# Stacked halves for the scores of a 32-head attention, and turns of two phases written out

**Profiler page.** One profiled execution on the slowest core, in us unless ns is written; L12 is line 12 of the kernel. 1 busy time (PEld: TensorE's weight loads), 2 busy tenths in 40 slices (PEclk: granted clock), 3 DMA queues, 4 the chain that ended last, 5 costly groups with the idle time before them and its releaser, 6 DMA issues.

```text
span 1784.1 us, 20534 instructions
## 1 busy us (share of the span) xinstructions
PE 1415.7 (79%) x6680; PEld 988.1 (55%) x6680; DVE 1125.3 (63%) x2692; ACT 544.9 (31%) x1311; POOL 331.9 (19%) x278
## 2 busy tenths in 40 slices
PE   3388873888737887478869999998878796986998
PEld 2155551556415654256558888884442535455887
DVE  6875648755487545866367777784372625436777
ACT  2244431544215432263322322321212121121322
POOL 1020010200112001110054454420010101005441
PEclk9699995999859997699979999998989898997999
DMA  9300000000000000000081111110000000000110
GB/s 307 107 7 0 1 1 0 6 0 0 1 0 6 0 0 1 0 0 0 0 216 48 50 44 47 32 44 1 7 0 6 0 0 6 0 0 27 45 35 24
DMA packets 59356, 47.62 MB, mean 27 GB/s; under 512 B 6896, under 2 KB 56464, under 8 KB 58672
## 3 DMA queue, kind: packets, MB, share of 16 engines
q1 hardware_dynamic: 59312, 47.16, 8.8%
HBM read 46.09 MB, written 1.05 MB: 26 GB/s over the span
## 4 chain that ended last, share of the span: by engine, by line
PE 60%; issue 18%; DVE 16%; ACT 3%; POOL 2%; DMA 0%; DVEq 0%; SPq 0%; POOLq 0%
PE bank L673 41%; PE bank L849 5%; PE bank L1002 4%; PE bank L1009 3%; PE bank L987 3%; ACT pairs L1076 2%; POOL pairs L611 2%; PE bank L834 1%; DVE pairs L1564 1%; DVE pairs L1339 1%; DVE pairs L1345 1%; DVE pairs L1338 1%; PE bank L698 1%; DVE pairs L1576 1%; DVE pairs L1468 1%
## 5 line engine op out<-in xcount | busy, mean ns | idle before, releaser
L673 PE MATMUL bank<-parts 128*128 128x512 f32 (+1 forms) x2400 | 427.5, 341 | 19.2 <-DVE arena L1690 13.4
L673 PEld LDWEIGHTS bank<-parts 128*128 128x128 f32 x2400 | 375.5, 193 | 71.0 <-DVE arena L1690 14.2
L1076 ACT ACTIVATE pairs<-bank 128x512 f32<-128x512 f32 (+4 forms) x280 | 149.9, 553 | 550.6 <-PE bank L673 210.7
L611 POOL TENSOR_TENSOR pairs<-pairs,neg_half 128x1 f32<-128x1 f32 x104 | 61.8, 594 | 1138.6 <-DVE pairs L1346 1138.6
L673 PE MATMUL bank<-arena,pairs 128*128 128x512 f32 (+3 forms) x640 | 225.3, 503 | 30.6 <-ACT pairs L1076 21.6
L673 PE MATMUL bank<-pairs 128*128 128x128 f32 (+1 forms) x704 | 175.7, 393 | 15.4 <-ACT pairs L1076 10.6
L673 PEld LDWEIGHTS bank<-arena,pairs 128*128 128x128 f32 (+1 forms) x640 | 112.3, 182 | 122.4 <-issue 72.3
L1722 DVE SCALAR_TENSOR_TENSOR x_sb<-bank,arena,x_sb 128x256 f32<-128x256 f32 x400 | 165.9, 478 | 21.1 <-PE bank L673 19.7
L849 PE MATMUL bank<-arena,pairs 128*128 128x256 f32 x512 | 121.4, 386 | 18.8 <-ACT pairs L1076 18.8
L579 POOL TENSOR_TENSOR parts<-arena,ones 128x768 fp32r<-128x768 f32 x50 | 93.4, 1869 | 199.3 <-PE bank L673 192.1
L673 PEld LDWEIGHTS bank<-pairs 128*128 128x128 f32 x704 | 103.7, 211 | 45.8 <-issue 31.1
(11 more groups left out here) (171 smaller groups left out, 1783.8 us busy)
## 6 DMA issues: line engine op xcount, KB each, us to landing
arena<-L_ffn_weg SPq DMA_DIRECT2D x32, 128.0 KB, 2.2
arena<-L_ffn_weu SPq DMA_DIRECT2D x32, 128.0 KB, 2.3
arena<-L_ffn_wed SPq DMA_DIRECT2D x32, 128.0 KB, 2.3
arena<-L_ffn_W SPq DMA_DIRECT2D x2, 1024.0 KB, 5.9
arena<-ctx SPq DMA_DIRECT2D x16, 128.0 KB, 2.2
arena<-L_xattn_Wq SPq DMA_DIRECT2D x1, 2048.0 KB, 14.5
arena<-L_xattn_Wo SPq DMA_DIRECT2D x1, 2048.0 KB, 17.2
arena<-L_ffn_wq SPq DMA_DIRECT2D x1, 2048.0 KB, 10.6
```

The costliest lines, as they stand in the source:

```text
L611: ins = pool.tensor_tensor(w.st[:, 2:3], w.st[:, 1:2], neg_half[:, 0:1], ALU.pow)
L673: ins = pe.matmul(o, l, r, start=(k == 0), stop=(k == len(pairs) - 1))
L1076: return act.activation(o, src, ACT.Copy, scale=scale)
```

**Timings so far.**

| what | value |
|---|---|
| median of three runs | 1786.85 us |
| the profiled execution's own time | 1786.04 us |
| its span in the trace | 1784.1 us |
| PE busy | 1415.7 us (79%) |
| DVE busy | 1125.3 us (63%) |
| ACT busy | 544.9 us (31%) |
| POOL busy | 331.9 us (19%) |
| PE busy in the 100 us from 1320 us on, one turn of phase 2 | 80.90 us |
| PE busy in the 220 us from 440 us on, in phase 1 | 160.21 us |

**Computes.**

```python
    def _L2_xattn_ref(q, k, v, Wq, Wk, Wv, Wfc, bfc):
        EMBED = 256
        HEADS = 32
        GROUPS = 8
        GROUP_HEADS = HEADS // GROUPS
        HEAD_DIM = EMBED // HEADS
        N, S_, _ = q.shape
        qh = (q @ Wq.T).reshape(N, S_, HEADS, HEAD_DIM).transpose(0, 2, 1, 3)
        kh = (k @ Wk.T).reshape(N, S_, GROUPS, HEAD_DIM).transpose(0, 2, 1, 3)
        vh = (v @ Wv.T).reshape(N, S_, GROUPS, HEAD_DIM).transpose(0, 2, 1, 3)
        kh = jnp.repeat(kh, GROUP_HEADS, axis=1)
        vh = jnp.repeat(vh, GROUP_HEADS, axis=1)
        score = jnp.einsum('bhqd,bhkd->bhqk', qh, kh) / math.sqrt(HEAD_DIM)
        attn = jax.nn.softmax(score, axis=-1)
        out = jnp.einsum('bhqk,bhkd->bhqd', attn, vh)
        out = out.transpose(0, 2, 1, 3).reshape(N, S_, EMBED)
        return out @ Wfc.T + bfc
...
    x = x + _L2_xattn_ref(_layernorm(x, axis=-1), ctx_2048, ctx_2048, L2_xattn_Wq, L2_xattn_Wk, L2_xattn_Wv, L2_xattn_Wfc, L2_xattn_bfc)
```

**Change tried.** The scores of `l2x` are computed from operands of type fp32r in place of float32. A projected key or query has 32 rows for four groups. It is now computed three times over, on partitions 0 to 95. ScalarE copies the block as fp32r; on one of the three blocks (the keys' third, the queries' second) VectorE writes the difference between the float32 value in PSUM and the rounded one. One matmul over 128 partitions so sums high by high, high by low and low by high. Partitions 96 to 103 carry the turned maxima, also as a rounded part and a rest. Because a set of partitions now holds four groups and not eight, keys and queries are made in two sets `t`. There are eight maxima reductions as before, over the same 512 columns. The maxima go through eight transposes (four before), and ScalarE copies them below the queries in two pieces, where VectorE added them in one. Both phases' turns are written out as Python loops, so each engine's program holds four copies of a turn with constant wait values. The new tiles take the end of the arena. The entries of `PACE` for `l2x` are new, and a few others move slightly.

```diff
@@ -59,19 +59,19 @@
...
-        l2x0=(0, 5.46, 6.59, 9.57, 10.62, 11.58, 12.56, 13.52, 14.57, 15.58, 16.6, 19.56, 21.55, 22.54, 24.45,
...
+        l2x0=(0, 5.46, 6.59, 12.5, 12.92, 13.16, 13.4, 17.56, 17.86, 18.16, 18.46, 21.9, 23.45, 24.26, 24.83,
...
@@ -163,7 +167,11 @@
         parts = sb("parts", [P, PARTS], F32R)
         sb("pairs_rest", [P, PAIRS - PARTS])
         ARENA = 48700 - PAIRS
-        arena = sb("arena", [P, ARENA])
+        HALVES = 6656
+        with nc.sbuf_tensor("arena", [P, ARENA], F32) as arena:
+            pass
+        sb("arena_front", [P, ARENA - HALVES])
+        halves = sb("halves", [P, HALVES], F32R)
         used = [0]
         def take_pairs(*dims):
@@ -223,7 +231,7 @@
         wq0, wk0, wv0, wo0 = take(DC, D), take(DC, D), take(DC, D), take(DC, D)
         w1q, w2q = take(DC, 1024, dt=BF16), take(8, D, dt=BF16)
         HQ, HKV, HD = 16, 4, 128
-        EXP_BANK = (1, 0)
+        EXP_BANK, TOP_BANK = (0, 1), (2, 3, 0, 1)
         wq1, wk1, wv1, wo1 = take(DC, HQ * HD), take(DC, HKV * HD), take(DC, HKV * HD), take(HQ, D)
         raw = arena[:, used[0]:used[0] + 8448]
         wqf, wkf, wvf, wof = take(DC, HQ * HD), take(DC, HKV * HD), take(DC, HKV * HD), take(HQ, D)
@@ -273,12 +281,9 @@
         sg = [pairs[:, PARTS + k * 512:PARTS + (k + 1) * 512] for k in range(2)]
         hid = [pairs[:, PARTS + k * 512:PARTS + (k + 1) * 512] for k in range(2, 4)]
-        wq2, wk2, wkp2, wv2, wo2 = take(DC, D), take(DC, 64), take(DC, P), take(DC, 64), take(DC, D)
-        wqp2 = take(DC, 4, P)
+        wq2, wk2, wkp2, wv2, wo2 = take(DC, D), take(DC, 64), take(DC, 2, P), take(DC, 64), take(DC, D)
+        wqp2 = take(DC, 8, P)
         bo2 = take(D)
-        kexp = [take(8, P) for _ in range(PAIR)]
-        up_q, dn_q = take(DC, 1024, dt=I32), take(8, D, dt=I32)
-        up_s, dn_s = take(DC, 1024), take(8, D)
         up_w, dn_w = take(DC, 1024), take(8, D)
         upaT, upb = take(D), take(1024)
         dnaT, dnb = take(1024), take(D)
@@ -289,6 +294,18 @@
         kcol3 = take(P)
+        assert used[0] <= ARENA - HALVES, used[0]
+        used[0] = ARENA - 8192
+        up_q, dn_q = take(DC, 1024, dt=I32), take(8, D, dt=I32)
+        up_s, dn_s = take(DC, 1024), take(8, D)
+        for p, w in enumerate(W):
+            n = p * HALVES // 2
+            w.keys = halves[:, n:n + 1024].rearrange("p (t g k) -> p t g k", t=2, g=4)
+            w.queries = halves[:, n + 1024:n + 2048].rearrange("p (t q) -> p t q", t=2)
+            w.k0 = halves[:, n + 2048:n + 2304].rearrange("p (t k) -> p t k", t=2)
+            w.tops = halves[:, n + 2304:n + 3328].rearrange("p (t n) -> p t n", t=8)
+            w.tops_f32 = arena[:, ARENA - HALVES + n + 2304:ARENA - HALVES + n + 3328].rearrange("p (t n) -> p t n", t=8)
+
         SEMS = {}
         def s(name):
@@ -305,7 +322,7 @@
         PROJECTED = (("l0x", "l0f", "l1x", "l1f"), ("l2x", "l2f", "l3x"))
         SUMMED = (("l0x", "l0f", "l1x"), ("l2x", "l2f", "l3x"))
-        THREAD_LINKS = (dict(l0x=13, l0f=26, l1x=8, l1a=21, l1f=20), dict(l2x=6, l2f=8, l3x=14))
+        THREAD_LINKS = (dict(l0x=13, l0f=26, l1x=8, l1a=21, l1f=20), dict(l2x=9, l2f=8, l3x=14))
         def in_turn(i, events, event, last=0):
@@ -405,13 +422,13 @@
         def paired(eng, name, l2x, rest):
-            with eng.Fori(0, TURNS) as i:
+            for i in range(TURNS):
                 weave(name, ("l2x0", l2x(i, 0)), ("l2x1", l2x(i, 1)))
                 weave(name, ("rest0", rest(i, 0)), ("rest1", rest(i, 1)))
         def staggered(eng, name, front, back):
-            with eng.Fori(0, TURNS) as i:
+            for i in range(TURNS):
                 weave(name, ("front0", front(i, 0)), ("front1", front(i, 1)))
                 weave(name, ("back0", back(i, 0)), ("back1", back(i, 1)))
@@ -640,11 +657,14 @@
                 pool.memset(t, 0.0).then_inc(s("padded"), 1)
                 pool.wait_ge(s("padded"), n + 1)
             for c in range(DC):
-                pool.tensor_copy(wkp2[:, c, :].rearrange("p (j n) -> p j n", j=4)[:, :, 0:16],
-                                 wk2[:, c, :].rearrange("p (j n) -> p j n", j=4)).then_inc(s("padded"), 1)
-                for r in range(4):
-                    ins = pool.tensor_copy(wqp2[:, c, r, :].rearrange("p (j g d) -> p j g d", j=4, g=4)[:, :, 0:2, :],
-                                           wq2[:, c, :].rearrange("p (j g r d) -> p j g r d", j=4, g=2, r=4)[:, :, :, r, :])
+                for t in range(2):
+                    pool.tensor_copy(wkp2[:, c, t, 0:96].rearrange("p (b n) -> p b n", b=3),
+                                     wk2[:, c, 32 * t:32 * t + 32].unsqueeze(1).to_broadcast([P, 3, 32]))
+                    for r in range(4):
+                        ins = pool.tensor_copy(
+                            wqp2[:, c, 4 * t + r, 0:96].rearrange("p (b g d) -> p b g d", b=3, g=4),
+                            wq2[:, c, :].rearrange("p (g r d) -> p g r d", g=8, r=4)[:, 4 * t:4 * t + 4, r, :]
+                            .unsqueeze(1).to_broadcast([P, 3, 4, 8]))
                 ins.then_inc(s("padded"), 1)
             def l2x(i, p):
@@ -961,51 +981,53 @@
                 w, b = W[p], PB[p]
                 yield
                 landed(pe, "l2x")
-                pe.wait_ge(s("padded"), 6)
+                pe.wait_ge(s("padded"), 4)
                 pe.wait_ge(st("ct", p), of_turn(i, 16, 16 * (TURNS + 1)))
-                mm(b[3][:, 0:P], [(wkp2[:, c, :], w.ct[:, c, :]) for c in range(DC)]).then_inc(st("cross_k", p), 1)
+                for t in range(2):
+                    ins = mm(b[3][:, t * P:(t + 1) * P], [(wkp2[:, c, t, :], w.ct[:, c, :]) for c in range(DC)])
+                ins.then_inc(st("cross_k", p), 1)
                 mm(b[2][:, 0:64], [(w.ct[:, c, :], wv2[:, c, :]) for c in range(DC)]).then_inc(st("cross_v", p), 1)
                 yield
                 turn(i, p, "l2x_hn", w.hn, 0)
                 yield
                 pe.wait_ge(st("rows_moved", p), moved_nth(i, "l2x_hn"))
-                for r in range(4):
-                    ins = mm(b[1][:, r * P:(r + 1) * P], [(wqp2[:, c, r, :], w.hT[:, c, :]) for c in range(DC)])
-                ins.then_inc(st("cross_q", p), 1)
+                for t in range(2):
+                    for r in range(4):
+                        ins = mm(b[t][:, r * P:(r + 1) * P], [(wqp2[:, c, 4 * t + r, :], w.hT[:, c, :]) for c in range(DC)])
+                    ins.then_inc(st("cross_q", p), 1)
                 for k in range(8):
                     yield
-                    a, j = k // 4, k % 4
+                    t, r = k // 4, k % 4
                     if k == 0:
+                        pe.wait_ge(st("cross_values", p), nth(i, 1, TURNS))
                         pe.wait_ge(st("cross_keys", p), nth(i, 1, TURNS))
-                        pe.wait_ge(st("cross_qs", p), nth(i, 1, TURNS))
-                    if k == 2:
-                        pe.wait_ge(st("cross_values", p), nth(i, 1, TURNS))
-                    if a:
-                        pe.wait_ge(st("gqa_max", p), eighth(i, j))
-                    r, half = j, 4 * a
-                    ins = pe.matmul(b[j][:], w.big2[:, r * P:(r + 1) * P],
-                                    kexp[p][:, half:half + 4, :], start=True, stop=True)
-                    ins.then_inc(st("gqa_s", p), 1)
-                yield
-                pe.wait_ge(st("gqa_max", p), eighth(i, 7))
-                for r in range(4):
-                    ins = pe.transpose(b[0][:, r * P:(r + 1) * P], w.big2[:, 512 + r * P:512 + (r + 1) * P], ident[:])
-                ins.then_inc(st("cross_wide0", p), 1)
+                        pe.wait_ge(st("cross_qs", p), nth(i, 2, TURNS))
+                    if k == 3:
+                        pe.wait_ge(st("cross_qs", p), nth(i, 2, TURNS + 1))
+                    if k >= 4:
+                        pe.wait_ge(st("gqa_max", p), nth(i, 4, 8 * TURNS + k - 4))
+                    pe.matmul(b[TOP_BANK[k % 4]][:], w.queries[:, t, r * P:(r + 1) * P], w.keys[:, t, :, :],
+                              start=True, stop=True).then_inc(st("gqa_s", p), 1)
+                yield
+                pe.wait_ge(st("cross_wide0", p), nth(i, 1, TURNS))
+                for t in range(2):
+                    for r in range(4):
+                        ins = pe.transpose(b[t][:, r * P:(r + 1) * P], w.tops_f32[:, 4 * t + r, :], ident[:])
+                    ins.then_inc(st("cross_wide1", p), 1)
                 def scores(f):
-                    g = 2 * (f % 4) + f // 4
-                    if f == 0:
-                        pe.wait_ge(st("cross_wide1", p), nth(i, 1, TURNS))
-                    if f >= 2:
+                    if f < 2:
+                        pe.wait_ge(st("split_q", p), nth(i, 4, 2 + f))
+                    else:
                         pe.wait_ge(st("gqa_exp", p), eighth(i, f - 2))
-                    pe.matmul(b[EXP_BANK[f % 2]][:], kexp[p][:, g, :], w.big2[:, 0:512], start=True, stop=True)\
```

(89 more changed lines are left out.)

**Outcome.** Faster: a run takes 4.2% less time than it did.

The changed kernel takes 1710.22 us (median of four runs, 1709.36 to 1714.57), beside 1785.68 us for the kernel before in the same comparison. The ratio is 0.9582, with a 95% interval of 0.9559 to 0.9606.

The account below looks back on a forecast made before the run. The prediction took TensorE to bound the third layer's attention. From 1786.85 us it subtracted 48 us for the scores (12 us in each of four turns) and 4 us for written-out turns, giving 1735 us, range 1714 to 1754 us.

Parts of the forecast that it names:

- That TensorE bounds the attention: Third layer's attention: TensorE has hardly a gap, idling 4.0 us in 370 before the line-1002 matmuls; DVE and ACT wait for it.
- That TensorE sheds 17 us a turn: Phase 2 attention: score matmuls cost 22.8 us less, doubled projections and transposes 6 us more, so TensorE sheds about 17 us.
- The first term: Attention scores: 32 matmuls a turn fall from 0.95 us each to 0.24 us, 30 us to 7.6 us, 22.8 us less.
- That 5 us a turn are given back to VectorE and ScalarE: Attention: maxima and exponentials outlast their matmuls and splitting adds steps across engines, so 5 us a turn are lost again.
- the forecast had 48: Attention of phase 2: the new scores save 12 us a turn, 48 us in four turns.
- That writing the turns out saves 4 us: Both phases: writing turns out removes register arithmetic and branches, 4 us; most issue time lies between dependent instructions and stays.
- The way to the other side: Written-out programs, phase 1 above all, fetched more slowly: 64 us more issue, about 1799 us; slower by over 0.2%: chance 0.04.
- the issue share: Whole kernel: issue is 18% of the chain, but most lies between dependent instructions and stays.

**Why the prediction missed: both gains were larger than forecast.**

**The main cause.** The kernel became 75 us faster chiefly because each of the 128 score matmuls of 128x512 in the 32-head attention takes one pass instruction in fp32r where it took two instructions in float32, in a stretch that TensorE bounds. With everything of the change kept and only these operands read as float32 again, the kernel took 1777.33 us instead of 1710.22. Phase 2 was then 416.0 us long instead of 347.9, so the pass is worth 68.1 us. The steps that the change adds took 9.2 us of this back (416.0 us beside 406.8 with the old scores written out), which leaves some 59 to 61 us. The second cause is that phase 1 no longer ends its turns with a loop's jump, worth 13 to 15 us.

**That TensorE bounds the attention: right.** Before, it was busy for 53.5 us of the 55.4 us that the attention of two sequences took, and after for 36.8 of 40.1 us.

**That TensorE sheds 17 us a turn: near, in part by luck, as two errors work against each other.** The prediction took 22.8 us off for the score matmuls and put 6 us on for the doubled projections and transposes. In one turn of phase 2, which takes two sequences through, TensorE was busy for 80.2 us before, 65.4 after, and 84.7 with the changed kernel's scores read as float32. The pass hence took off 19.3 us and the added work put on 4.5 us, net 14.8 us. The first term was mis-sized because the prediction priced a float32 matmul at 0.95 us and the fp32r one at 0.24. When the second kind of score matmul alternates with a value matmul, it goes from 1.06 to 0.43 us in the chain of waits, 0.63 us less where the prediction had 0.71.

The Trainium skill, in "TensorE: Matmul & The Clock Gate", section "Wait — 56ns, not 53.3ns?", gives 215.7 ns from start to start for a 512-column pass at 2.4 GHz. The trace agrees roughly: the chain has 0.24 us for one fp32r score matmul. The Trainium skill, in "FP8 and Floating Point Precision", section "TensorE Precision Notes", says that true float32 takes four passes through the array. By these two places of the Trainium skill, an estimate for one float32 matmul is 0.86 us, and the trace has 3.43 us for four float32 matmuls in a row before the change, 0.86 us each.

**That 5 us a turn are given back to VectorE and ScalarE: wrong, and the first failed step.** TensorE's idle time in one turn was 19.1 us before (99.3 - 80.2) and 19.5 us after (84.9 - 65.4). Almost nothing was given back: the turn became 14.4 us shorter where 12 were forecast. The prediction compared the 16 reductions that take the maxima, 0.69 us each and 11 us together, with their own short matmuls. But the 11 us do not stand behind those matmuls alone. The other sequence's query projection, 3.73 us, and its value matmuls lie between them, and VectorE is busy for 18.5 of the attention's 40.1 us. The only new gap of note is 2.33 us, before the turned maxima. Over all of phase 2 the added steps cost 2.3 us a turn, those on TensorE included. With the new scores and both phases in loops, phase 2 took 347.5 us instead of 408.7, 61 us less, where the forecast had 48.

**That writing the turns out saves 4 us: wrong in size, and the second failed step.** The prediction saw only register arithmetic and branches spread over the program. With the old scores and the turns written out the kernel took 1771.88 us, 13 us less than the kernel before. With the new scores and only phase 1 in a loop it took 1725.64 us, 15 us more than the changed kernel; with only phase 2 in a loop it took 1712.52 us, a difference of 2 us that the intervals do not tell from none. The traces show what happens in phase 1. At each of the three ends between iterations the first instruction on VectorE waits 2.5 to 2.8 us for nothing but its own issue, 7.9 us in all. From a mark in one turn to the same mark in the next it is 215.9, 217.1 and 218.4 us in the loop, and 211.9, 214.6 and 211.9 us with the same scores written out, 12.9 us less in all. All but 0.4 us of that lies in the 18 to 24 us from an end to the next mark; over the rest of the three turns the two kernels take 582.6 and 582.2 us. With two turns joined in one iteration, each engine still works out all its wait values in registers, and the two steps that cross no jump take 212.7 and 213.0 us. So the time sits at the ends, and the arithmetic, where the prediction looked, is no large part of it.

The rest of the time at an end goes with TensorE's clock. At the second end TensorE is granted 0.64 of its clock over 19 us, where the changed kernel has 1.00, and eight instructions of 128x512 take 5.86 us instead of 3.67. How much of this the jump causes stays open. With the old scores written out the clock was 0.82 over the same stretch, with no jump there, and that step is the one of 214.6 us.

Joining turns did not help the whole kernel, which took 1787.21 us with two turns in each iteration. With the body twice as long, TensorE waited 3.84 us for its own issue at the one end left in phase 1 (0.15 us before), and VectorE 3.07 us at the one in phase 2 (0.26 to 0.30 us before). These waits take back part of what the missing jumps gave; why the median shows no gain at all stays open.

The Trainium skill, in "Runtime: NRT & Kernel Launch", section "Instruction fetch mechanics", says that a taken branch whose target is outside the fetched window stalls until the target is fetched. The traces fit it: the stall stands at the jump in phase 1, where VectorE has some 350 instructions a turn (1402 over four turns), and is at most 0.3 us in phase 2, which has 146. With two turns in an iteration of phase 2, some 292 instructions, it is 3.07 us. TensorE stalls in phase 1 only once its some 736 matmul instructions a turn are doubled. So in these traces the stall comes with the length of the body, for each engine at a length of its own; that the stall is a fetch was not tested by itself.

**The way to the other side, that the written-out programs are fetched more slowly: did not happen.** The instruction queues moved 0.87 MB instead of 0.46, and in the profile of the changed kernel TensorE, VectorE, ScalarE and GpSimd never wait more than 0.25 us for their own issue.

**What the issue share meant.** It fell from 18% of the chain to 2%, and was 17% with the new scores in loops, but the 16 points, some 280 us, were never to be had. In loops the chain is often broken off into a long piece of issue, with the new scores one of 13.3 us on GpSimd in a single turn, where the engine only stood idle. The prediction was right not to count it as time, and wrong to use it as the place to look for what a loop costs.

**What stays open.** With both phases in loops the new scores took 1737.0 us in the median, 11 us more than with phase 1 alone in a loop. The two loops' separate costs, 15 and 2 us, do not add up to the 27 us between that kernel and the changed one. Its profiled run, at 1725.24 us, shows nothing of it; its other runs had a lower granted clock, and where in the program they lost it no trace shows. At equal granted clock less is left to explain: at 0.903 the new scores took 1725.24 us with both phases in loops and 1714.57 us written out, and at 0.907 the old ones took 1782.61 and 1784.26 us in loops and 1771.81 to 1772.53 us written out. By these few runs some 11 us of the gain stand at the same clock, and the rest goes with it.

**What to carry to other kernels.**

Before giving back part of a saving to the other engines, ask what else the bounding engine has to do meanwhile. With two sequences woven together, a chain of reductions of one is hidden behind the other's projections, and the busy share of the other engines over the stretch (here 46% for VectorE) says more than comparing one reduction with one matmul. To price a loop, look at the first instruction of an iteration on each engine and at the granted clock of the 20 us behind it, in each loop separately: a long body may pay 3 to 7 us at every jump and a short one nothing. Joining iterations to save jumps makes the body longer, and here an engine that had not stalled at its jump then did.

A float32 product of few rows can be stacked as high by high, high by low and low by high in one contraction over the partitions left over. It then costs one fp32r matmul and not two float32 instructions. Price the splitting by doubling what it doubles: here it took 4.5 us of TensorE a turn and returned 19.3.

**What the runs showed that was not expected.**

The granted clock over a run moves the time even where nothing else differs. In 22 runs of the kernel before on one chip it lay between 0.896, with 1793.69 us, and 0.911, with 1776.66 and 1780.68 us. Nearly all the spread goes with it (correlation -0.97 over the 22 runs). In the four runs of the changed kernel it lay between 0.903 and 0.906, and the times within 5.2 us of each other.

The pauses at the ends of the loop in phase 1 went with more than their own length. They add up to 7.9 us on VectorE, and the steps over these ends were 12.9 us longer than with the old scores written out and 15.1 us longer than in the changed kernel. At the end of the second turn, the kernel before fell behind the changed one by 3.0 us between two turnings of rows around the 2.55 us stall (457.81 to 465.51 us beside 453.30 to 457.97 us), and by 3.0 us more in the next 16 us, at the lower clock (465.51 to 481.88 us beside 457.97 to 471.32 us).
